# Two attention and two expert layers on one core: the last two experts' chunks by column, and eleven sequences gathered and added in the expert layer

## The diff under test

The table in HBM is laid out by column: 256 rows of expert 0, 256 rows of expert 1 and so on, then the next 256 rows of each (a row's place past a column border gets seven columns' rows added). The last two experts' chunks are done by column, in the order (6,0) (6,1) (7,0) (7,1) (6,2) (7,2) (6,3) (7,3) (6,4) (7,4). The sequences of a column are gathered and added when its last chunk is stored: eleven in the expert layer (with three scale groups), five in the attention. The last expert's weights are split six units earlier and at intervals of two units, not four. GpSimd prepares the table's offsets at the start of the first attention.

```diff
-GATHER_AT = {-3: (4, 5), -2: (6, 7), -1: (8,), 0: (9,), 1: (10,), 2: (11,), 3: (12,), 4: (13,), 5: (14,), 6: (15,)}
+GATHER_AT = {-1: (11,), 0: (12,), 1: (13,), 2: (14,), 3: (15,)}
...
-              1: {-2: (4, 5), -1: (6, 7), 0: (8,), 1: (9,), 2: (10,), 3: (11,), 4: (12,), 5: (13,), 6: (14,), 7: (15,)}}
+              1: {0: (11,), 1: (12,), 2: (13,), 3: (14,), 4: (15,)}}
 SCALE_AT = {0: {-2: (1, 4, 6), 0: (2, 4, 6), 4: (3, 2, 3), 8: (4, 2, 3)},
-            1: {-3: (1, 0, 6), 0: (2, 2, 6), 4: (3, 2, 3), 8: (4, 2, 3)}}
+            1: {1: (3, 2, 3), 5: (4, 2, 3)}}
...
+    def route_columns(pool):
+
+        pool.wait_ge(r_ready, R_READY)
+        for b in range(B):
+            here = slice(b * TT, (b + 1) * TT)
+            first = COLUMN * (b * CAP // COLUMN + 1)
+            last = pool.tensor_scalar(r_next[:, here], r_base[:, here], -1.0, float(first), ALU.mult, ALU.add)
...
+            dve.wait_ge(columns_set, 2)
+            V.tensor_tensor(r_past[:, :, :], r_pk[:, 0, :, :], r_next[:, here].unsqueeze(1).broadcast_to([P, 2, RT]),
+                            ALU.is_ge)
...
+            link(dve, V.scalar_tensor_tensor(r_row[:, :, :], r_past[:, :, :], float((E0 - 1) * COLUMN), r_row[:, :, :],
+                                             ALU.mult, ALU.add))
...
-                [(e, c) for e in range(2, E0) for c in range(NC)]
+                [(e, c) for e in range(2, E0 - 2) for c in range(NC)] + \
+                [(6, 0), (6, 1), (7, 0), (7, 1), (6, 2), (7, 2), (6, 3), (7, 3), (6, 4), (7, 4)]
...
-            WEIGHTS_AT.update({((e - 1) * NC + 1) * FT + 4 * i: (e, i) for e in range(3, E0) for i in range(6)})
+            WEIGHTS_AT.update({((e - 1) * NC + 1) * FT + 4 * i: (e, i) for e in range(3, E0 - 1) for i in range(6)})
+            WEIGHTS_AT.update({((E0 - 2) * NC + 1) * FT - 6 + 2 * i: (E0 - 1, i) for i in range(6)})
...
-            LATE = (E0 - 1) * NC
-            GATHERS_BEHIND = {LATE: (0, 6), LATE + 1: (6, 16)}
-            COMBINE_IN = {(LATE + 2) * FT + 3 + 4 * m: m for m in range(4)}
-            SCALE_IN = (E0 * NC - 1) * FT + 3
+            GATHERS_BEHIND = {32: (0, 3), 33: (3, 6), 35: (6, 9), 37: (9, 11)}
+            COMBINE_IN = {241: 0, 244: 1, 247: 2, 249: 3, 252: 4, 255: 5, 263: 6, 266: 7, 269: 8, 275: 9, 278: 10}
+            SCALE_IN = {250: 0, 257: 1, 271: 2}
...
-                        r0 = ORDER[q][0] * ROWS0 + ORDER[q][1] * CH + t * P
+                        r0 = (ORDER[q][1] * E0 + ORDER[q][0]) * CH + t * P
...
+                        for u in range(YB):
+                            pool.wait_ge(y_sent[u], 16 * len(range(u, q + 1, YB)))
+                        for j in range(4 * (m1 - m0)):
+                            if m0 < 9:
+                                pool.wait_ge(h_done, (q + 1) * FT + 5 + FT * j // 12)
+                            gather(pool, early, m0 + j // 4, j // 2 % 2, j % 2, (ORDER[q][1] + 1) * E0 * CH)
...
-                if SCALE_IN <= v:
-                    for k in range(3):
-                        scale_step(dve, 1, 0, 3 * (v - SCALE_IN) + k)
+                for first, group in SCALE_IN.items():
+                    if first <= v < first + 4:
+                        for k in range(3):
+                            scale_step(dve, 1, group, 3 * (v - first) + k)
...
             def last_rows(dve):
                 take(dve, STEPS - 1)
+                row_stats(dve, 1, 10)
+                mean_and_var(dve, 1, 10)
```

More of the change, by code:

```diff
@@ L152, in flamingo_kernel @@
     r_base = rb("seq_base", [P, NT], F32)
+    r_next = rb("first_of_next_column", [P, NT], F32)
+    r_past = rb("in_next_column", [P, 2, RT], F32)
+    columns_set = sem("r_columns_set")
+    COLUMN = 256
     r_lg = rb("logits", [P, RT, E0], F32)
@@ L341, in route_choose @@
                 V.tensor_tensor(r_tmp[:, 1, k, :, :], r_oh[:, k, :, :], r_pr[:, :, :], ALU.mult)
+    def route_columns(pool):
[4 more added lines that the diff above has]
+            last = pool.tensor_scalar(r_next[:, here], r_base[:, here], -1.0, float(first), ALU.mult, ALU.add)
+        last.then_inc(columns_set, 1)
+        pool.wait_ge(columns_set, 1)
+        for b in range(B):
+            here = slice(b * TT, (b + 1) * TT)
+            past = (E0 - 1) * COLUMN * (b * CAP // COLUMN)
+            last = pool.tensor_scalar(r_base[:, here], r_base[:, here], float(past), None, ALU.add)
+        last.then_inc(columns_set, 1)
     def route_place(dve, n, bank, part):
@@ L359, in route_place @@
             V.tensor_scalar(r_keep[:, :, :], r_pk[:, 0, :, :], float(CAP), None, ALU.is_le)
-            link(dve, V.scalar_tensor_tensor(r_row[:, :, :], r_tf[:, :, :].rearrange("p t k -> p k t"), float(ROWS0),
+            dve.wait_ge(columns_set, 2)
+            V.tensor_tensor(r_past[:, :, :], r_pk[:, 0, :, :], r_next[:, here].unsqueeze(1).broadcast_to([P, 2, RT]),
+                            ALU.is_ge)
+            link(dve, V.scalar_tensor_tensor(r_row[:, :, :], r_tf[:, :, :].rearrange("p t k -> p k t"), float(COLUMN),
                                              r_pk[:, 0, :, :], ALU.mult, ALU.add))
+            link(dve, V.scalar_tensor_tensor(r_row[:, :, :], r_past[:, :, :], float((E0 - 1) * COLUMN), r_row[:, :, :],
+                                             ALU.mult, ALU.add))
             link(dve, V.tensor_tensor(r_row[:, :, :], r_row[:, :, :],
@@ L1359, in _ @@
                     set_buffers(pool, 1, v, kT2, qT2, None)
+                else:
+                    route_columns(pool)
                 for i in range(-3, B + 3):
@@ L1672, in store @@
                 def store(q):
-                    r0 = ORDER[q][0] * ROWS0 + ORDER[q][1] * CH
+                    r0 = (ORDER[q][1] * E0 + ORDER[q][0]) * CH
                     pool.wait_ge(y_out, q + 1)
@@ L1693, in gpsimd @@
                     if q in GATHERS_BEHIND:
[L1694 to L1703, removed]
+                        m0, m1 = GATHERS_BEHIND[q]
+                        if m0 == 0:
+                            pool.wait_ge(w_lo, 6 * E0)
+                        for u in range(YB):
[4 more added lines that the diff above has]
+                            gather(pool, early, m0 + j // 4, j // 2 % 2, j % 2, (ORDER[q][1] + 1) * E0 * CH)
                 for u in range(YB):
```

## The program it belongs to

```python
x = x + tanh(g_xattn[0]) * attention0(layernorm(x), ctx)   # causal weights
x = x + tanh(g_ffn[0])   * experts0(layernorm(x))          # below
x = x + tanh(g_xattn[1]) * attention1(layernorm(x), ctx)   # rope, band of 128 keys
x = x + tanh(g_ffn[1])   * experts1(layernorm(x))
# experts0: 8 experts, 2 per row, at most 80 rows of each expert's table per 256-row sequence
dispatch   = einsum('bsm,bsec->ebcm', hidden, dispatch_mask)
expert_out = einsum('ebch,ehm->ebcm', silu(dispatch @ w1) * (dispatch @ w3), w2)
final      = einsum('ebcm,bsec->bsm', expert_out, combine_mask)
```

## The kernel as it stood

| what | before |
|---|---|
| median of 3 runs | 1802.16 us (1800.55 to 1804.23) |
| the profiled execution, its own time | 1807.45 us |
| its span | 1805.3 us |
| PE (TensorE matmul) busy | 1589.8 us, 88% |
| DVE (VectorE) busy | 1247.1 us, 69% |
| ACT (ScalarE) busy | 997.9 us, 55% |
| POOL (GpSimd) busy | 769.0 us, 43% |

### One profiled run, no edit

The page is one execution under the profiler, slowest core; times in us unless marked ns, Lnnn a source line. Parts: engine busy times, 40 slices in busy tenths (PEclk is TensorE's granted clock), DMA queues, the critical chain, the costliest instruction groups (busy, mean ns, idle before and its releaser), DMA issues. The chain is left out here.

```text
span 1805.3 us, 44956 instructions
## 1 busy us (share of the span) xinstructions
PE 1589.8 (88%) x16664; PEld 1228.7 (68%) x16664; DVE 1247.1 (69%) x3666; ACT 997.9 (55%) x1732; POOL 769.0 (43%) x932
## 2 busy tenths in 40 slices
PE   4699999787999999999998588888887689999995
PEld 3455666456788888888887355566554379898863
DVE  4778888855546655655646889988887266857766
ACT  4477877664435444544543355665554458777641
POOL 2255657787310010001023734442464144777754
PEclk9899999998999999999999789999998799999998
DMA  5655646233165446455342543432344356899944
GB/s 160 146 118 135 122 107 137 52 113 93 51 207 182 144 155 201 126 176 190 129 135 69 124 84 83 83 78 57 69 81 123 149 170 216 279 297 297 302 128 128
DMA packets 297707, 257.02 MB, mean 142 GB/s; under 512 B 198048, under 2 KB 270156, under 8 KB 296217
## 3 DMA queue, kind: packets, MB, share of 16 engines
q1 hardware_dynamic: 271256, 168.84, 34.9%
q0 software_dynamic: 26240, 85.32, 14.5%
HBM read 102.98 MB, written 107.74 MB: 117 GB/s over the span
## 5 line engine op out<-in xcount | busy, mean ns | idle before, releaser
L1725 PE MATMUL ps<-m_xT,m_w_halves 128*128 128x256 f16 x3360 | 415.1, 274 | 0.0
L1725 PEld LDWEIGHTS ps<-m_xT,m_w_halves 128*128 128x128 f16 x3360 | 329.5, 98 | 40.1 <-ACT a_probs L1182 0.4
L1182 ACT ACTIVATE a_probs<-ps 128x1024 f32<-128x1024 f32 (+1 forms) x256 | 234.6, 916 | 171.9 <-PE ps L1009 169.9
L1756 PE MATMUL ps<-m_w_halves,m_hiddenT 128*128 128x256 f16 x1680 | 230.4, 274 | 8.3 <-DVE m_hiddenT L1885 5.9
L1306 POOL TENSOR_TENSOR a_probs<-a_probs,a_half_above 128x512 f32<-128x512 f32 x128 | 163.7, 1281 | 150.8 <-ACT a_probs L1182 150.4
L1810 ACT ACTIVATE m_hiddenT<-m_hidden 128x256 f16<-128x256 f32 x280 | 116.4, 416 | 189.1 <-DVE m_hidden L1880 187.8
L1009 PE MATMUL ps<-a_Q,a_K 32*128 32x256 f16 (+1 forms) x2048 | 148.6, 265 | 71.3 <-DVE a_neg_max L1398 33.0
L1675 POOL DMA_DIRECT2D expert_out<-m_y x40 | 28.9, 723 | 419.2 <-DVE m_y L1868 200.8
L1885 DVE TENSOR_TENSOR m_hiddenT<-m_hidden,m_hiddenT 128x256 f16<-128x256 f32 x280 | 119.4, 426 | 124.7 <-ACT m_hiddenT L1810 124.4
L1009 PEld LDWEIGHTS ps<-a_Q,a_K 32*128 32x128 f16 x2048 | 83.3, 95 | 156.4 <-issue 63.0
L1401 DVE TENSOR_REDUCE a_qT<-ps 128x4 f16<-128x1024 f32 x128 | 156.6, 1223 | 47.5 <-PE ps L1020 46.1
(11 more groups left out here) (309 smaller groups left out, 3028.1 us busy)
## 6 DMA issues: line engine op xcount, KB each, us to landing
routed<-m_zeros POOLq DMA_DIRECT2D x32, 768.0 KB, 3.9
r_space<-routed SPq DMA_DIRECT2D x48, 512.0 KB, 5.5
routed_out<-m_y SPq DMA_DIRECT2D x48, 512.0 KB
r_w_load<-in_L_w SPq DMA_DIRECT2D x24, 896.0 KB, 7.0
dispatched<-r_x_halves SPq DMA_DIRECT2D x10, 1024.0 KB, 5.4
expert_out<-m_y POOLq DMA_DIRECT2D x40, 256.0 KB, 2.6
a_ctx_in<-in_ctx SPq DMA_DIRECT2D x32, 256.0 KB, 3.0
m_experts_load<-in_L_experts SPq DMA_DIRECT2D x18, 384.0 KB, 3.6
```

Source lines behind the costliest of these rows:

```text
L1182: A(pr[:, g % 2, 2 * jp:2 * jp + 2, :], SC[:, :, 0:SPAN], ACT.Exp, scale=1.0 / math.sqrt(DH)).then_inc(asem["ex"], 1)
L1725: last = mm(psum[:, v % HB, m * CH:(m + 1) * CH], wh[u][:, ws_, m, d_ * F0 + f_ * P:d_ * F0 + (f_ + 1) * P], xT[:, q % XB, xs_ * KT + d_, ...
L1756: last = mm(down_of(q, t), hT[:, hs_, f_, t * P:(t + 1) * P], wh[u][:, ws_, 2, f_ * D:(f_ + 1) * D], start=f_ == 0 and k == 0, stop=f_ == ...
```

## Expected

The prediction took TensorE to bound the expert layer's last steps and VectorE the second attention's start-up. It summed -16 (12 start-up, 4 steady iterations) and +7 (expert layer) to -9 us: 1793 us, range 1783 to 1803.

## Timing with the edit

Run time went down by 0.54%.

The changed kernel takes 1795.4 us (median of 7 runs, 1793.77 to 1798.73) against 1804.23 us before (7 runs, 1799.0 to 1807.99). The ratio is 0.9946, 95% interval 0.9929 to 0.9963: 8.8 us less. The profiled spans are 1793.2 and 1805.3 us, 12.1 apart; the profiled execution of before took 1807.45 us, 3.2 above its median, so the traces show somewhat more than the medians.

The account below looks back on a forecast made before the run.

Parts of the forecast that it names:

- the new rows of the table: Table preparation beside the attention: a few small operations, expected to cost little.
- The price in the expert layer: Last 40 expert-layer units: VectorE falls some 8 us behind, buffers hide about 2, TensorE loses 6 to 7 us.
- The forecast's sum: VectorE's 38 us in the expert layer (sequences, scale steps, output evictions) against about 30 us spare over 40 units.
- The gathers behind the second last column: End of the expert layer: the last gathers are tight but should land in time.
- The start-up: Second attention's start-up, taken as saturated on VectorE: four of the seven moved sequences lie there; 12 us shorter.
- VectorE is the limit: Second attention's start-up: VectorE busy 9.57 of 10 us against 4.46 of TensorE.
- the sixteen gathers: Second attention's start-up: sixteen gathers also leave GpSimd there; no size given.
- The steady iterations: Attention iterations with TensorE and VectorE both nearly full: three sequences and a scale chain leave, 4 us gained.
- TensorE's 1.97 us a unit less VectorE's 1.23: Last steps of the first expert layer: hidden products 1.97 us apart, bare VectorE unit about 1.23, spare 0.74 per unit.

## Looking back

### Why the prediction was right, and where its reasons were not

The main cause: moving the gathers, additions and row statistics of seven sequences out of the second attention shortens it by 23.4 us in the traces (423.5 to 400.1 us from its first normalisation to its last residual addition), and makes the end of the expert layer, which now does that work, 7.8 us longer. The step from that layer to the attention is 3.5 us longer, too. That leaves 12 us in the two traces (what lies ahead of these stages is 2.0 us shorter, what lies behind them 2.1 longer) and 8.8 us in the medians (1804.23 to 1795.4 us, ratio 0.9946, interval 0.9929 to 0.9963). The forecast was 1793 us, 9 less than before, by 16 gained (12 in the attention's start-up, 4 in its steady iterations) and 7 lost in the expert layer.

- **What moves, not how the table lies.** The prediction took the new rows of the table to cost little. With layout and order kept and the seven sequences put back into the attention, the ratio to before was 1.0013 (0.9988 to 1.0039), and the attention took 422.2 us. Layout and order are only what allows the move.
- **The price in the expert layer: right, in mechanism and size.** The forecast was that VectorE, in order, would have more to do in the last 40 units than TensorE's pace allows, and that TensorE would lose 6 to 7 us. TensorE's waits for VectorE's half of the hidden rows grew from 1.8 to 7.6 us, and the last 49 units from 97.0 to 104.8 us. With the additions and statistics of seven sequences cut to 8 of 256 columns, all gathers and waits in place, the units took 99.0 us. The forecast's sum left out the splits of the next layer's weights, 0.95 us of VectorE each; the longest wait, 1.30 us, is in a unit with one. The gathers behind the second last column did land in time: VectorE has no wait for a gather in this layer.
- **The start-up: right in size, wrong in cause.** The step that failed is that "VectorE is the limit" there, read from 9.57 of 10 busy us. The start-up, from the first normalisation to the first score, did become 10.4 us shorter (12 were forecast). But with VectorE's additions and statistics for the seven sequences cut to 8 of 256 columns, and the gathers still in the attention, the first score came only 0.9 us earlier. With one gather in place of four for each of them, and VectorE's work full, it came 4.6 us earlier; with both, 9.3. GpSimd's gathers, 1.26 us each from start to start, stood in front of its sums that make the rotated queries and keys: before, the first sum came 2.95 us after VectorE had its input ready, and in the changed kernel GpSimd waited for VectorE. The prediction named the sixteen gathers and gave them no price. VectorE's work stood right behind them, and a busy share of 96% did not say which engine held the start-up. How the 9.3 us divide is not exact, since TensorE's granted clock was 0.67 and 0.68 with one cut and 0.80 with both.
- **The steady iterations: undersized, and the cause is open.** Forecast 4 us; behind the first score the attention is 13.0 us shorter (376.7 to 363.7 us). None of that lies ahead of the first residual addition, where the changed kernel takes 2.5 us longer and adds as many rows as before. All of it, 15.5 us, lies between the first and the last residual, where 20 additions become 8: VectorE's time for them falls from 10.5 to 4.6 us and its waits for gathers from 5.8 to 1.9. There TensorE's granted clock was 0.94 before and 0.97 after. Two kernels with the same work in that stretch took 320.2 us at 0.94 and 313.7 at 0.98. Scaled by the clock's average or by TensorE's busy time, that gives an estimate of 5 to 8 of the 15.5 us for the clock. The prediction had no term for it, and no run shows whether the change brings the better clock: nearly the same kernel, with one sequence's statistics later, had 0.96 and 309.4 us in place of 305.8. No run takes the rest apart.
- **The step between the layers: left out.** From the last gating to the attention's first normalisation it takes 11.6 us in place of 8.1. With the last row statistics moved away from it, it still took 11.5. Of the 3.5 us added, 2.8 stand between GpSimd's last store and its first operation of the attention; the cause was not found.

So the total was right partly by luck: an undersized gain and a missing cost stood against each other, 7 us more gain in the traces than forecast and 4 to 5 us more cost.

### What to carry to other kernels

Where two in-order engines are both nearly full, take the work of either away alone before saying which one holds the stage: here the cut of VectorE's work brought the first score 0.9 us earlier, that of GpSimd's gathers 4.6, and both 9.3. Look at the granted clock of each stretch before reading such differences closely. When a cut stands in for a move, compare stage by stage: here both cuts together took 18.6 us off the attention and the move 22.1, but ahead of the first residual addition that was 17.3 and 7.7. Price a gather as time on the engine that issues it, in front of that engine's next operation, as well as a transfer. When work moves to a stage that another engine bounds, add up the moved engine's whole round per unit (its wait for the engine in between included) against that pace: TensorE's 1.97 us a unit less VectorE's 1.23, taken over 40 units, gave a loss of 6 to 7 us, and TensorE's waits grew by 5.8.

### What the runs showed of the hardware

The same addition (128 x 256, both inputs in SBUF) is dearer beside GpSimd's arithmetic. It took 473 ns in the changed expert layer, where GpSimd only issues DMA, and 645 ns on average in the attention before: 808 in the start-up, 560 to 565 behind it. From the timeline of before, VectorE's additions, and GpSimd's sum that meets the third pair:

```profile
1002.08 2.65 DVE L788 SCALAR_TENSOR_TENSOR x_res<-r_space,gather_weight,x_res 128x256 f32<-128x256 f32 x2
1006.34 0.87 DVE L788 SCALAR_TENSOR_TENSOR x_res<-r_space,gather_weight,x_res 128x256 f32<-128x256 f32 x2
1011.16 2.04 DVE L788 SCALAR_TENSOR_TENSOR x_res<-r_space,gather_weight,x_res 128x256 f32<-128x256 f32 x2
```

```profile
1011.35 1.16 POOL L1314 TENSOR_TENSOR a_kT<-a_k_rotated,a_kT 128x512 f16<-128x512 f32 x1
```

A pair takes 0.87 us alone and 2.04 when GpSimd's sum of 1.16 us (1011.35 to 1012.51) falls into it: longer by about that sum. The first pair (2.65 us from 1002.08) meets the sum of 1.28 us at 1002.75 of the GpSimd timeline in the result; it is 1.78 us longer than a pair alone, more than that sum accounts for. The Trainium skill states in "SBUF — State Buffer", section "SBUF: two separate sides", that a VectorE operation with two SBUF inputs and a GpSimd operation that reads SBUF take one port pair in turns, each for its whole instruction. This trace agrees, with 2.04 against 0.87 us; that VectorE is held by the port pair itself is the page's account, and no run here isolates it.

GpSimd's step from its last store in one layer to its first operation in the next was 4.8 us in the kernel before and 7.6 us in the three kernels with eleven sequences in the expert layer. That was not expected and is not explained.

The granted clock of TensorE can differ between kernels that do the same in a stretch. From 1372 to 1382 us in the kernel before, TensorE was busy 7.12 of 10 us at 2.4 GHz, and in the next 10 us it had 1.2 GHz (granted 0.50). In the kernel with four sequences and one gather for each of seven it was busy 7.11 of 10 us in the same place of the attention (1357.9 to 1367.9 us), and kept 2.4 GHz in the next 10 us. Why is not shown.
